# Input splits ahead of scales, an output product by channel chunks, and weight splits on GpSimd in an eight-core transformer kernel

## The chip, the cores and the metric

One Trainium2 chip, all 8 cores, one launch. Each core computes its own stretch of output rows (408 to 624 of 2048 tokens of one of two batch entries) and recomputes the history that the stretch needs, so that the cores don't talk to each other. The metric is the device time of the slowest core in microseconds. TensorE's clock has two levels here, 1.2 and 2.4 GHz; the profile gives the granted clock as a share of the higher one.

## The reference

Two modulated layers on x [2, 2048, 256]; mod is silu(c) times a weight matrix and gives shift, scale and gate vectors for each.

```python
# layer 0
h = layernorm(x) * (1 + ca) + sa;  x = x + ga * attention(h)          # 16 heads, causal
h = layernorm(x) * (1 + cb) + sb
h = silu((h @ w1.T) * s1) * ((h @ w2.T) * s2)                         # ternary weights, 256 -> 1024
h = gelu((h @ h1.T) * sh1);  h = gelu((h @ h2.T) * sh2)               # 1024 -> 1024
x = x + gb * ((h @ w3.T) * s3)                                        # 1024 -> 256
# layer 1
h = layernorm(x) * (1 + ca) + sa
x0, x1, v = split(short_conv(h @ w_in + b_in));  v = v * x1
y = causal_long_convolution(v, implicit_filter) + v * filt_bias       # per channel, 1024 taps
x = x + ga * ((y * x0) @ w_out + b_out)
h = layernorm(x) * (1 + cb) + sb
for l in range(2):                                                    # "local" layers
    h = h + local_attention(shift_token(h)) @ wo[l]                   # windows of 128, 8 heads
    t = layernorm(shift_token(h)) * lg[l] + lb[l]
    a, g = split(t @ w1[l] + b1[l])                                   # 256 -> 2 x 682
    h = h + (a * gelu(g)) @ w2[l] + b2[l]                             # 682 -> 256
x = x + gb * h
```

## The kernel before, in words

Activations lie with channels on partitions: 256 channels are DC = 2 chunks of P = 128, tokens run along the free axis. The program is a chain of blocks. In a block each engine has a hand-written list of instructions with semaphore waits, and a block ends when all engines have reached its end, so that no engine's next instruction starts before the slowest engine's last. `Weights.start` (L190) and the like issue loads on SyncE's queue (SP) ahead of the block that uses them.

Products that need float32 accuracy in few passes are made of two parts of each operand: `hi`, the value rounded to the fp32r type, and `lo`, the rest. `cut` (L550 to L552) does this on VectorE, a cast and a subtraction, and `products` (L558 to L560) multiplies hi by hi, hi by lo and lo by hi.

**Feed-forward of layer 0** (`ffn0`, L1350 on). `layernorm` "ln1" runs first in a block of its own over 4 tiles of 424 tokens and loads the first RAW = 2 weight chunks (`FfnBuffers.start`, L1343; issued at 650.03 us, where that block begins). `ffn0` then goes in two halves of TPH = 2 tiles through the pair layer (w1 and w2 together, 8 chunks), H1, H2 (8 each) and W3 (2). SyncE first issues five loads of scale vectors (L1404), then weight chunks as raw buffers come free (`w_cut`). VectorE waits for all five scales, makes three derived vectors (L1465 to L1467), splits weight chunks 0 and 1 (`cut_weights`), and splits the half's input H in four pieces (`cut_piece`, order: both tiles of channel chunk 0, then both of chunk 1). Only then it splits one chunk further for each chunk and does the gates (L1501, L1504, both reading PSUM) of what TensorE makes (L1419 to L1421) and ScalarE passes through tanh (L1453). TensorE's first product of a tile needs both channel chunks of its input. X is updated at L1510.

**Long convolution** (`long_conv`, L1723 on, and `conv_out`, L1797 on). 32 groups of 8 channels; TensorE multiplies small Toeplitz strips (L1769), ScalarE copies each group's result into Y (L1784) with channels spread over 4 partition quadrants. After each quarter (8 groups, 64 channels) ScalarE drains and issues 4 stores, one for each quadrant, to y_dram (L1792). The block ends when all 16 stores have landed. `conv_out` reads y_dram back with channels on partitions, in two token tiles of 384 with both channel chunks each (L1816), VectorE adds the filter's bias term (L1830) and multiplies by X0 (L1834), TensorE multiplies by w_out (L1847), ScalarE adds the bias (L1857), VectorE updates X (L1838). SyncE issues the loads for the local layers behind its two loads of Y, GpSimd clears buffers, and VectorE makes window masks (`local.mask`).

**Local layers** (`Local.run`). For each of two: `attn1`, during which SyncE loads the feed-forward's weights; `layernorm` over 2 tiles of 320 (first) or 312 tokens (second) on TensorE (L451, L458), VectorE (L466, L473, L477) and ScalarE (L484 to L492), GpSimd having nothing to do (the first of these two blocks begins near 1466.4 us, with TensorE's first matmul at 1466.57); and `ffn1`. The hidden size 682 makes HC = 6 chunks. ScalarE casts the `hi` of the input tile (L2357) and of the weight chunks (L2360, L2361), VectorE subtracts for `lo` (L2384; L2390, L2391): two chunks ahead of the loop, then one in each step of the first tile. TensorE waits for `w_lo` of its chunk (first product L558), then for the hidden values' split with a lag of two chunks (L2349 to L2351). Both layers share one set of raw weight buffers in `arena`.

Of the kernel before, what the change touches and what calls it, by code (L numbers as in the profile page):

```python
# [24 lines left out]
F32 = mybir.dt.float32  # L25
# [8 lines left out]
P = 128  # L34
D = 256
# [23 lines left out]
OW = 48  # L59
# [1264 lines left out]
class FfnBuffers:  # L1324


    def __init__(self, core, st):
        io = core.io
        sb = lambda n, sh, d=F32: st.enter_context(core.nc.sbuf_tensor("f0_" + n, sh, d))
        self.raw = [sb(f"raw{k}", [P, FC, P]) for k in range(RAW)]  # L1330
# [14 lines left out]
    def start(self, sp):  # L1345
        for m in range(RAW):
            self.load(sp, m)


def ffn0(core, H, W):  # L1350
# [6 lines left out]
    scales_in, scales, w_cut, x_cut, pair_ps, tanh_s, half_s, gate_s, d_ps, gelu_s, w3_ps, x_done, done_s = (  # L1357
        core.sem("f0_" + n) for n in
        "scales_in scales w_cut x_cut pair_ps tanh half gate d_ps gelu w3_ps x_done done".split())
# [5 lines left out]
    for half in range(HALVES):  # L1365
        for layer, n in (("H", DC), (PAIR_, FC), (H1, FC), (H2, FC)):
            for o in range(n):
                for t in range(TPH):
                    pieces[half, layer, o, t] = len(pieces)
# [15 lines left out]
    with ExitStack() as st:  # L1385
# [13 lines left out]
        with nc.Block() as block:  # L1399

            @block.sync
            def _(sp):
                for n, name in (("s1", "w1s"), ("s2", "w2s"), ("sh1", "h1s"), ("sh2", "h2s"), ("s3", "w3s")):
                    sp.dma_start(W.scales[n][:], io[name]).then_inc(scales_in, 16)  # L1404
# [58 lines left out]
            def _(dve):  # L1463
                dve.wait_ge(scales_in, 16 * 5)
                nc.vector.tensor_tensor(g3[:], core.mod[:, 0, GB], s3[:], ALU.mult).then_inc(done_s, 1)  # L1465
                nc.vector.scalar_tensor_tensor(s12[:], s1[:], 0.5, s2[:], ALU.mult, ALU.mult).then_inc(done_s, 1)
                nc.vector.tensor_scalar(s1h[:], s1[:], 0.5, None, ALU.mult).then_inc(scales, 1)  # L1467
                dve.wait_ge(done_s, 2)
# [15 lines left out]
                for m in range(CUT - 1):  # L1484
                    cut_weights(m)
                for m, c in enumerate(chunks):
                    if c.layer == PAIR_ and c.o == 0:
# [3 lines left out]
                        for o in range(DC):  # L1491
                            for t in range(TPH):
                                cut_piece(c.half, "H", o, t, H[:, o, WINDOW.at(c.half * TPH + t)])
                    cut_weights(m + CUT - 1)
# [44 lines left out]
def tokens_back(VB, c, tokens):  # L1539

    return backwards(VB[:, c], S - tokens.stop, tokens.stop - tokens.start)

# [180 lines left out]
def long_conv(core, R, strips, ahead):  # L1723
# [4 lines left out]
    group_done, y_sb, y_out = (core.sem("lc_" + n) for n in "group_done y_sb y_out".split())  # L1728
# [3 lines left out]
    SLOTS = D // QUADS  # L1732
    PARTS = 4
    PER_PART = strips.n // PARTS
    with ExitStack() as st:
        Rs = [st.enter_context(nc.sbuf_tensor(f"lc_R{k}", [P, STRIP, NJ], F32)) for k in range(STRIPS)]
        Y = st.enter_context(nc.sbuf_tensor("lc_Y", [P, SLOTS, OW], F32))
        with nc.Block() as block:

            @block.sync  # L1740
            def _(sp):
# [3 lines left out]
                ahead.start(sp)  # L1745

# [29 lines left out]
            def _(act):  # L1776
                for b in range(STRIPS):
                    act.sem_inc(freed[b], 1)
                dst = core.y_dram.rearrange("(s q) (m n) -> q m s n", q=QUADS, n=OW)
                for g in range(strips.n):  # L1780
# [6 lines left out]
                    if (g + 1) % PER_PART == 0:  # L1787
                        part, slots = g // PER_PART, slice((g + 1 - PER_PART) * SPS, (g + 1) * SPS)
# [7 lines left out]
def conv_out(core, VB, X0, W, local):  # L1796
# [4 lines left out]
    y_in = [core.sem(f"co_y_in{b}") for b in range(2)]  # L1801
    with ExitStack() as st:
# [3 lines left out]
        yc = [sb(f"yc{b}", [P, DC, T]) for b in range(2)]  # L1806
        z = [sb(f"z{b}", [P, DC, T]) for b in range(2)]
        y = [sb(f"y{b}", [P, DC, T]) for b in range(2)]
        at_kept = lambda u: slice(CONV.at(u).start - KEEP0, CONV.at(u).stop - KEEP0)
        with nc.Block() as block:  # L1810

            @block.sync
            def _(sp):
                for u in range(CONV.n):
                    src = core.y_dram.rearrange("(c p) t -> p c t", p=P)[:, :, u * T:(u + 1) * T]
                    sp.dma_start(yc[u][:], src).then_inc(y_in[u], 16)  # L1816
# [7 lines left out]
            def _(dve):  # L1824
                dve.wait_ge(W.loaded, W.all)
                nc.vector.tensor_tensor(gbo[:], core.mod[:, 1, GA], bo[:], ALU.mult).then_inc(gbo_s, 1)
                for u in range(CONV.n):
                    dve.wait_ge(y_in[u], 16)
                    for c in range(DC):
                        op = nc.vector.scalar_tensor_tensor(z[u][:, c], tokens_back(VB, c, CONV.at(u)), fb[:, c:c + 1], yc[u][:, c],  # L1830
                                                            ALU.mult, ALU.add)
                    op.then_inc(z_s, 1)
                    dve.wait_ge(z_s, 2 * u + 1)
                    nc.vector.tensor_tensor(z[u][:], z[u][:], X0[:, :, at_kept(u)], ALU.mult).then_inc(z_s, 1)  # L1834
# [6 lines left out]
            def _(pe):  # L1841
                pe.wait_ge(W.loaded, W.all)
                for u in range(CONV.n):
                    pe.wait_ge(z_s, 2 * (u + 1))
                    for c in range(DC):
                        for k in range(DC):
                            mm = nc.tensor.matmul(PS[:, 2 * u + c, 0:T], wo[:, k, c * P:(c + 1) * P], z[u][:, k],  # L1847
                                                  start=(k == 0), stop=(k == DC - 1))
                    mm.then_inc(o_ps, 1)
# [853 lines left out]
```

## Time and profile before

| what | us |
|---|---|
| median of 3 runs | 1699.23 |
| lowest, highest | 1698.79, 1728.99 |
| the profiled execution's own time | 1693.21 |
| its span on the slowest core (core 6) | 1691.4 |
| spans of the other cores | 1669.6 to 1688.4 |
| mean granted clock of the cores | 0.922 to 0.930 |

The span goes from the first to the last instruction of a core; 1.8 us of the execution's time lie around it. A timeline row has start, duration, engine, line and operation, the tiles written and read, the count of merged instructions, and in brackets how long the engine had idled and what ended it.

### The profile page before, as it was taken

What the parts mean: (1) busy time and instruction counts of PE and PEld (TensorE: products, weight loads), DVE (VectorE), ACT (ScalarE), POOL (GpSimd) and SP (SyncE); (2) the same over time, 40 slices, a digit from 0 to 9 for tenths busy, and PEclk for the clock granted to TensorE, in tenths of its full rate; (3) what the DMA queues carried; (4) which work ended last, traced back from release to release, by engine and by line L of the source; (5) the groups of instructions that cost most, each with busy time, mean ns of one, the idle gap of its engine ahead of it and who ended that gap; (6) DMA issues with size and microseconds to landing.
All of it is one profiled execution on the core that took longest, in us unless ns stands there. A gap on an engine that the chain in (4) does not pass through costs nothing. (4 is left out here: it accounts for less than half of the span.)

```text
span 1691.4 us, 31609 instructions; the slowest of 8 cores (1669.6 to 1691.4 us)
## 1 busy us (share of the span) xinstructions
PE 1465.4 (87%) x13140; PEld 1039.8 (61%) x13140; DVE 952.8 (56%) x1928; ACT 661.0 (39%) x1267; POOL 99.4 (6%) x162
## 2 busy tenths in 40 slices
PE   6655999999999965899998999978796789788978
PEld 2543444444444342899997999945685445485547
DVE  5545788887888215954439543376322455455546
ACT  2411666666666613211102111057332345524552
POOL 2100121212121100000000000000000000000000
PEclk9865999999999867999999999999898799999999
DMA  5351121222120021221111211020397400000000
GB/s 179 121 155 63 38 53 48 53 50 51 47 57 13 9 76 38 67 67 62 50 38 53 72 59 54 13 79 1 91 233 186 148 1 1 1 20 33 1 1 16
DMA packets 82638, 101.38 MB, mean 60 GB/s; under 512 B 21180, under 2 KB 66332, under 8 KB 80831
## 3 DMA queue, kind: packets, MB, share of 16 engines
q1 hardware_dynamic: 68222, 94.66, 19.8%
q0 software_dynamic: 9216, 2.18, 0.9%
q10 hardware_dynamic: 5090, 3.05, 0.6%
q8 instruction: 72, 1.18, 0.3%
q14 instruction: 38, 0.31, 0.1%
HBM read 85.75 MB, written 13.20 MB: 59 GB/s over the span
## 5 line engine op out<-in xcount | busy, mean ns | idle before, releaser
L1084 DVE TENSOR_REDUCE a0s_mx<-PS 128x1 f32<-128x512 f32 (+3 forms) x688 | 350.0, 563 | 95.9 <-PE PS L1139 89.2
L1114 ACT ACTIVATE a0s_PT<-PS 128x1024 f32<-128x1024 f32 (+1 forms) x208 | 201.4, 993 | 126.7 <-PE PS L1162 122.7
L1139 PE MATMUL PS<-a0s_KS,a0s_QS 49*128 49x512 f32 (+3 forms) x688 | 218.8, 435 | 26.0 <-PEq L678 13.5
L1178 PE MATMUL PS<-a0s_PT,a0s_VU 128*17 128x384 f32 (+3 forms) x1856 | 194.4, 435 | 0.8 <-ACT a0s_PT L1114 0.8
L1139 PEld LDWEIGHTS PS<-a0s_KS,a0s_QS 49*128 49x128 f32 x688 | 116.4, 202 | 97.2 <-DVE a0s_mx L1084 55.6
L1162 PE MATMUL PS<-a0s_QS,a0s_KS 51*128 51x512 f32 (+3 forms) x640 | 164.3, 421 | 11.3 <-DMA a0s_QS<-a0s_mrow 9.3
L1419 PE MATMUL PS<-f_B,f_w_hi 128*128 128x424 f32 x384 | 138.3, 360 | 22.6 <-DVE f_B L552 14.1
L1460 ACT ACTIVATE f_tmp<-PS,f_sh 128x424 f32<-128x424 f32 x64 | 39.3, 615 | 258.6 <-PE PS L1421 248.3
L1420 PE MATMUL PS<-f_B,f_w_hi 128*128 128x424 f32 x384 | 137.2, 357 | 0.0
L1421 PE MATMUL PS<-f_B,f_w_lo 128*128 128x424 f32 x384 | 137.0, 357 | 0.0
L1420 PE MATMUL PS<-f_A,f_w_hi 128*128 128x424 f32 x320 | 113.4, 354 | 0.0
L1419 PE MATMUL PS<-f_A,f_w_hi 128*128 128x424 f32 x320 | 113.4, 354 | 0.0
L1421 PE MATMUL PS<-f_A,f_w_lo 128*128 128x424 f32 x320 | 113.3, 354 | 0.0
L1162 PEld LDWEIGHTS PS<-a0s_QS,a0s_KS 51*128 51x128 f32 x640 | 89.8, 196 | 19.4 <-DMA a0s_QS<-a0s_mrow 9.9
L1419 PEld LDWEIGHTS PS<-f_B,f_w_hi 128*128 128x128 f32 x384 | 72.9, 190 | 29.9 <-issue 25.8
L1769 PE MATMUL PS<-strip,lc_R 128*16 128x48 f32 x4608 | 81.6, 238 | 10.4 <-DMA strip<-kpad 7.4
L1769 PEld LDWEIGHTS PS<-strip,lc_R 128*16 128x16 f32 x4608 | 77.8, 105 | 14.2 <-issue 13.4
L1137 PEld LDWEIGHTS PS<-above,lower 64*128 64x128 bf16 x448 | 25.4, 96 | 87.7 <-DVE a0s_mx L1084 74.7
L1053 POOL DMA_DIRECT2D o_dram<-a0s_O x64 | 68.3, 1131 | 184.5 <-ACT a0s_O L1102 184.5
L1137 PE MATMUL PS<-above,lower 64*128 64x128 bf16 x448 | 66.6, 232 | 8.7 <-DVE a0s_mx L1084 8.7
L1421 PEld LDWEIGHTS PS<-f_B,f_w_lo 128*128 128x128 f32 x384 | 72.8, 190 | 1.9
L1420 PEld LDWEIGHTS PS<-f_B,f_w_hi 128*128 128x128 f32 x384 | 72.8, 190 | 1.7
(250 smaller groups left out, 2441.6 us busy)
## 6 DMA issues: line engine op xcount, KB each, us to landing
strip<-kpad SPq DMA_DIRECT2D x32, 600.0 KB, 7.0
f_raw<-in_h SPq DMA_DIRECT2D x32, 512.0 KB, 3.5
a0s_QS<-q_parts SPq DMA_DIRECT2D x29, 256.0 KB
k_parts<-a0p_parts SPq DMA_DIRECT2D x16, 256.0 KB, 3.1
q_parts<-a0p_parts SPq DMA_DIRECT2D x8, 512.0 KB, 6.0
f_raw<-in_w SPq DMA_DIRECT2D x16, 256.0 KB, 2.6
a0s_KS<-k_parts SPq DMA_DIRECT2D x29, 128.0 KB
a0s_QS<-q_parts SPq DMA_DIRECT2D x29, 128.0 KB
```

Of the source, the lines that this page charges most:

```text
L1053: pool.dma_start(dst[:, i0:], src[:, i0:]).then_inc(o_out[h % 2], 16)
L1084: nc.vector.tensor_reduce(mx[h % 2][:, q, 2 * j + half:2 * j + half + 1], ps[:, 0:width(q, j, half)], AX_X, ALU.max).then_inc(p1_read, 1)
L1114: nc.scalar.activation(pt[:, :, lo:(qc + 1) * T0], PS[:, at:at + 2, lo - qc * T0:T0], ACT.Exp).then_inc(exp_done, 1)
L1137: nc.tensor.matmul(ps[:, w - P:w], core.lower2[tile(half, HALF), part], core.above2[tile(half, HALF), part], start=(part == 0), stop=True, ...
L1139: nc.tensor.matmul(ps[:, 0:w], QS[h % RING][tile(half, STK), q * P:(q + 1) * P], KS[h % RING][tile(half, STK), j * T0:j * T0 + w], start=n ...
L1162: nc.tensor.matmul(ps, KS[h % RING][tile(half, AUG), m * P:(m + 1) * P], QS[h % RING][tile(half, AUG), lo:(qc + 1) * T0], start=not diag, ...
L1178: mm = nc.tensor.matmul(PS[32 * g:32 * g + HD0 + 1, OB, i0 * P:T0], VU[h % RING][:, kt], probs[:, g, i0:], start=(kt == 0), stop=(kt >= ends),
L1419: nc.tensor.matmul(out, w_hi, x_hi[:, k, cols(t)], start=(k == 0), stop=False)
L1420: nc.tensor.matmul(out, w_hi, x_lo[:, k, cols(t)], start=False, stop=False)
L1421: mm = nc.tensor.matmul(out, w_lo, x_hi[:, k, cols(t)], start=False, stop=(k == n_k - 1))
L1460: nc.scalar.activation(tmp[p % TMP][:], PS[:, DENSE_BANK + i % 4, 0:T], ACT.Gelu, scale=sh[:, c.o:c.o + 1]).then_inc(gelu_s, 1)
L1769: mm = nc.tensor.matmul(PS[32 * q:32 * q + NI, b, i * OW:(i + 1) * OW], Rs[b][:, c, j0:j0 + NI], strips.buf[b][:, c, r:r + OW, lag], start ...
```

## The change

Three separate edits.

1. `ffn0`: the five scale loads are issued by SyncE in the norm's block. VectorE splits weight chunk 0, then the input pieces tile by tile, then waits for the scales and makes the derived vectors, then splits chunks 1 and 2.

```diff
 class FfnBuffers:
     def start(self, sp):
         for m in range(RAW):
             self.load(sp, m)
+        for n, name in (("s1", "w1s"), ("s2", "w2s"), ("sh1", "h1s"), ("sh2", "h2s"), ("s3", "w3s")):
+            sp.dma_start(self.scales[n][:], self.io[name]).then_inc(self.scales_in, 16)
...
             def _(dve):
-                dve.wait_ge(scales_in, 16 * 5)
-                nc.vector.tensor_tensor(g3[:], ...
+                def make_scales():
+                    dve.wait_ge(W.scales_in, 16 * 5)
+                    nc.vector.tensor_tensor(g3[:], ...
...
-                for m in range(CUT - 1):
-                    cut_weights(m)
+                cut_weights(0)
                 for m, c in enumerate(chunks):
                     if c.layer == PAIR_ and c.o == 0:
...
-                        for o in range(DC):
-                            for t in range(TPH):
+                        for t in range(TPH):
+                            for o in range(DC):
                                 cut_piece(c.half, "H", o, t, H[:, o, WINDOW.at(c.half * TPH + t)])
+                    if m == 0:
+                        make_scales()
+                        for k in range(1, CUT - 1):
+                            cut_weights(k)
                     cut_weights(m + CUT - 1)
```

2. `long_conv` and `conv_out`: Y and its store semaphores (one for each channel chunk) outlive the convolution's block, which no longer waits for the stores. Of the last quarter's four stores SyncE issues two. `conv_out` loads, weights and multiplies by channel chunk instead of by token tile; TensorE's outer loop is over the input chunk k, with all four accumulators open.

```diff
                 ahead.start(sp)
+                sp.wait_ge(y_sb, Y_PARTS)
+                store(sp, Y_PARTS - 1, range(QUADS // 2, QUADS))
...
-                        for q in range(QUADS):
-                            act.dma_start(dst[q, :, slots], Y[32 * q:32 * q + NI, slots]).then_inc(y_out, 16)
-                act.wait_ge(y_out, 16 * QUADS * PARTS)
+                        store(act, part, range(QUADS // 2 if part == Y_PARTS - 1 else QUADS))
...
-                for u in range(CONV.n):
-                    src = core.y_dram.rearrange("(c p) t -> p c t", p=P)[:, :, u * T:(u + 1) * T]
-                    sp.dma_start(yc[u][:], src).then_inc(y_in[u], 16)
+                for c in range(DC):
+                    sp.wait_ge(y_out[c], 16 * QUADS * Y_PARTS // DC)
+                    src = core.y_dram.rearrange("(c p) t -> p c t", p=P)[:, c]
+                    sp.dma_start(yc[:, c], src).then_inc(y_in[c], 16)
                 local.load(sp)
...
+                for c in range(DC):
+                    dve.wait_ge(y_in[c], 16)
+                    nc.vector.scalar_tensor_tensor(z[:, c], tokens_back(VB, c, ...), fb[:, c:c + 1],
+                                                   yc[:, c], ALU.mult, ALU.add).then_inc(z_s, 1)
+                    dve.wait_ge(z_s, 2 * c + 1)
+                    nc.vector.tensor_tensor(z[:, c], z[:, c], X0[:, c, kept_tokens], ALU.mult).then_inc(z_s, 1)
...
+                for k in range(DC):
+                    pe.wait_ge(z_s, 2 * (k + 1))
+                    for u in range(CONV.n):
+                        for c in range(DC):
+                            mm = nc.tensor.matmul(PS[:, 2 * u + c, 0:T], wo[:, k, c * P:(c + 1) * P], z[:, k, tile(u)],
                                                   start=(k == 0), stop=(k == DC - 1))
```

3. `ffn1`: GpSimd makes both parts of the weights, chunks 0 to 2 in the norm's block, 3 to 5 in the feed-forward's. ScalarE's and VectorE's `cut_weights` go.

```diff
+class Ffn1Parts:
...
+    def cut(self, pool, chunks):
+        nc, w1, w2, chunk = self.nc, self.W.buf["w1"], self.W.buf["w2"], self.chunk
+        pool.wait_ge(self.W.loaded, self.W.all)
+        for x in chunks:
+            for k in range(DC):
+                nc.gpsimd.tensor_copy(chunk(self.w1[0], x)[:, k], chunk(w1, x)[:, k])
+            nc.gpsimd.tensor_copy(self.w2[0][:, x], w2[:, x]).then_inc(self.w_hi, 1)
+            pool.wait_ge(self.w_hi, x + 1)
+            for k in range(DC):
+                nc.gpsimd.tensor_tensor(chunk(self.w1[1], x)[:, k], chunk(w1, x)[:, k], chunk(self.w1[0], x)[:, k].bitcast(F32), ALU.subtract)
+            nc.gpsimd.tensor_tensor(self.w2[1][:, x], w2[:, x], self.w2[0][:, x].bitcast(F32), ALU.subtract).then_inc(self.w_lo, 1)
+CUT_IN_NORM = 3
...
+            @block.gpsimd
+            def _(pool):
+                parts.cut(pool, range(CUT_IN_NORM, HC))
...
                 cut_tile(0)
                 act.wait_ge(W.loaded, W.all)
-                for x in range(CUT_AHEAD):
-                    cut_weights(x)
...
                               lambda c: lgb[:, layer, 0, c:c + 1], lambda c: lgb[:, layer, 1, c:c + 1], None,
+                              pool_work=lambda pool: parts.cut(pool, range(CUT_IN_NORM)))
```

## Rows read from the trace of the kernel before

**Rows 1.** The page: busy time, share of the span and instructions of TensorE

```profile
PE 1465.4 (87%) x13140; PEld 1039.8 (61%) x13140; DVE 952.8 (56%) x1928; ACT 661.0 (39%) x1267; POOL 99.4 (6%) x162
```

**Rows 2.** The timeline where the feed-forward of layer 0 begins

```profile
669.51 0.33 SPq L1404 DMA_DIRECT2D f_s<-in_w1s  x1
...
673.35 0.16 DVE L1465 TENSOR_TENSOR f_g<-mod,f_s 128x2 f32<-128x2 f32 x1 [4.10 <-DMA f_s<-in_w3s]
...
675.75 0.37 DVE L550 CAST f_B<-H 128x424 fp32r<-128x424 f32 x1
...
676.90 0.69 PE L1419 MATMUL PS<-f_B,f_w_hi 128*128 128x424 f32 x1 [11.06 <-DVE f_B L552]
```

**Rows 3.** The timeline of VectorE in the first gates of the pair layer

```profile
682.33 0.66 DVE L1504 SCALAR_TENSOR_TENSOR f_tmp<-f_hf,f_s,PS 128x424 f32<-128x424 f32 x1 [0.90 <-PE PS L1421]
...
684.48 0.59 DVE L1501 SCALAR_TENSOR_TENSOR f_hf<-f_th,PS 128x424 f32<-128x424 f32 x1 [0.44 <-ACT f_th L1453]
...
687.80 0.59 DVE L1501 SCALAR_TENSOR_TENSOR f_hf<-f_th,PS 128x424 f32<-128x424 f32 x1
...
693.35 0.59 DVE L1501 SCALAR_TENSOR_TENSOR f_hf<-f_th,PS 128x424 f32<-128x424 f32 x1
```

**Rows 4.** Windows: length, busy us (count) by engine, granted clock, DMA share, GB/s

```profile
676.90:682.90 6.00, 5.64 (x15) 4.79 (x16) 4.73 (x10) 0.61 (x1) 0.00 (x0) 0.50 0.33 92
682.90:690.00 7.10, 7.10 (x39) 6.96 (x38) 6.34 (x13) 1.84 (x3) 0.00 (x0) 0.99 0.10 36
```

**Rows 5.** The timeline of VectorE where the second half begins

```profile
894.36 0.59 DVE L1501 SCALAR_TENSOR_TENSOR f_hf<-f_th,PS 128x424 f32<-128x424 f32 x1
```

**Rows 6.** The timeline from the convolution's last stores to its last update

```profile
1292.33 1.83 ACTq L1792 DMA_DIRECT2D y_dram<-lc_Y  x4
1296.29 0.89 SPq L1816 DMA_DIRECT2D co_yc<-y_dram  x2
...
1301.07 1.15 DVE L1830 SCALAR_TENSOR_TENSOR co_z<-VB,co_fb,co_yc 128x384 f32<-128x384 f32 x2 [4.57 <-DMA co_yc<-y_dram]
...
1303.36 7.54 PE L1847 MATMUL PS<-co_z,co_wo 128*128 128x384 f32 x16 [12.13 <-DVE co_z L1834]
...
1312.19 0.96 DVE L1838 TENSOR_TENSOR X<-X,co_y 128x768 f32<-128x768 f32 x1 [1.48 <-ACT co_y L1857]
```

**Rows 7.** The timeline of the first local layer, from the norm's tail on

```profile
1472.07 0.89 DVE L473 TENSOR_TENSOR ln_xc<-ln_xc,ln_rs 128x320 f32<-128x320 f32 x2 [2.19 <-ACT ln_rs L492]
...
1474.64 0.80 DVE L477 TENSOR_SCALAR H<-ln_xc,arena 128x320 f32<-128x320 f32 x2
...
1476.49 0.82 DVE L2384 TENSOR_TENSOR f_h_lo<-H,f_h_hi 128x640 fp32r<-128x640 f32 x1 [1.05 <-ACT f_h_hi L2357]
...
1478.64 0.61 PE L558 MATMUL PS<-f_h_hi,f_w_hi 128*128 128x320 f32 x1 [6.59 <-DVE f_w_lo L2391]
```

**Rows 8.** Groups by form: busy, mean ns, idle before it and its releaser

```profile
L558 PE MATMUL PS<-f_h_hi,f_w_hi 128*128 128x312 f32 x40 | 13.8, 346 | 6.8 <-DVE f_w_lo L2391 6.8
L558 PE MATMUL PS<-f_h_hi,f_w_hi 128*128 128x320 f32 x40 | 13.3, 333 | 7.9 <-DVE f_w_lo L2391 7.9
```

**Rows 9.** GpSimd's instructions and one of VectorE's: timeline, and groups by form

```profile
7.75 0.69 DVE L389 SCALAR_TENSOR_TENSOR ft_arg<-ft_turns,ft_arg 128x512 f32<-128x512 f32 x1
...
7.82 0.77 POOL L289 TENSOR_SCALAR_AFFINE_SELECT below<-below 64x128 bf16<-64x128 bf16 x1
...
9.73 0.29 POOL L289 TENSOR_SCALAR_AFFINE_SELECT below<-below 64x128 bf16<-64x128 bf16 x1
...
108.01 1.48 POOL L1033 COPY a0s_VU<-VV 128x272 f32<-128x272 f32 x4 [51.60 <-POOLq L678]
...
251.97 0.90 POOL L1033 COPY a0s_VU<-VV 128x272 f32<-128x272 f32 x1
...
L1044 POOL TENSOR_TENSOR a0s_mparts<-a0s_neg,a0s_coarse 128x16 f32<-128x16 f32 x16 | 3.4, 213 | 0.0
L1043 POOL CAST a0s_mparts<-a0s_coarse 128x16 f32<-128x16 bf16 x16 | 3.1, 197 | 1.0
```

More of the change, by code:

```diff
@@ L1356, in ffn0 @@
     TPH = WINDOW.n // HALVES
-    scales_in, scales, w_cut, x_cut, pair_ps, tanh_s, half_s, gate_s, d_ps, gelu_s, w3_ps, x_done, done_s = (
+    scales, w_cut, x_cut, pair_ps, tanh_s, half_s, gate_s, d_ps, gelu_s, w3_ps, x_done, done_s = (
         core.sem("f0_" + n) for n in
-        "scales_in scales w_cut x_cut pair_ps tanh half gate d_ps gelu w3_ps x_done done".split())
+        "scales w_cut x_cut pair_ps tanh half gate d_ps gelu w3_ps x_done done".split())
     chunks = W.chunks
@@ L1366, in ffn0 @@
         for layer, n in (("H", DC), (PAIR_, FC), (H1, FC), (H2, FC)):
-            for o in range(n):
-                for t in range(TPH):
-                    pieces[half, layer, o, t] = len(pieces)
+            for o, t in [(o, t) for t in range(TPH) for o in range(n)] if layer == "H" else [(o, t) for o in range(n) for t in range(TPH)]:
+                pieces[half, layer, o, t] = len(pieces)
     before = {PAIR_: ("H", DC), H1: (PAIR_, FC), H2: (H1, FC), W3: (H2, FC)}
@@ L1720, in conv_out_weights, with long_conv @@
         ("fb", [P, DC], [(WHOLE, io["h_fb"])])])
-def long_conv(core, R, strips, ahead):
+def long_conv(core, R, strips, ahead, Y, y_out):
     nc, PS = core.nc, core.PS
-    group_done, y_sb, y_out = (core.sem("lc_" + n) for n in "group_done y_sb y_out".split())
+    group_done, y_sb = (core.sem("lc_" + n) for n in "group_done y_sb".split())
+    dst = core.y_dram.rearrange("(s q) (m n) -> q m s n", q=QUADS, n=OW)
     staged = [core.sem(f"lc_staged{k}") for k in range(STRIPS)]
@@ L1731, in long_conv, with store @@
     SPS = STRIP // QUADS
-    SLOTS = D // QUADS
-    PARTS = 4
-    PER_PART = strips.n // PARTS
+    PER_PART = strips.n // Y_PARTS
     with ExitStack() as st:
         Rs = [st.enter_context(nc.sbuf_tensor(f"lc_R{k}", [P, STRIP, NJ], F32)) for k in range(STRIPS)]
-        Y = st.enter_context(nc.sbuf_tensor("lc_Y", [P, SLOTS, OW], F32))
+        def store(queue, part, quads):
+            slots = slice(part * PER_PART * SPS, (part + 1) * PER_PART * SPS)
+            for q in quads:
+                queue.dma_start(dst[q, :, slots], Y[32 * q:32 * q + NI, slots]).then_inc(y_out[2 * part // Y_PARTS], 16)
         with nc.Block() as block:
@@ L1800, in conv_out @@
     gbo_s, z_s, o_ps, o_sb, x_done = (core.sem("co_" + n) for n in "gbo z o_ps o_sb x_done".split())
-    y_in = [core.sem(f"co_y_in{b}") for b in range(2)]
+    y_in = [core.sem(f"co_y_in{c}") for c in range(DC)]
     with ExitStack() as st:
@@ L1805, in conv_out @@
         gbo = sb("gbo", [P, DC])
-        yc = [sb(f"yc{b}", [P, DC, T]) for b in range(2)]
-        z = [sb(f"z{b}", [P, DC, T]) for b in range(2)]
+        yc, z = (sb(n, [P, DC, CONV.n * T]) for n in ("yc", "z"))
         y = [sb(f"y{b}", [P, DC, T]) for b in range(2)]
-        at_kept = lambda u: slice(CONV.at(u).start - KEEP0, CONV.at(u).stop - KEEP0)
+        kept_tokens = slice(CONV.start - KEEP0, CONV.start + CONV.n * T - KEEP0)
+        tile = lambda u: slice(u * T, (u + 1) * T)
         with nc.Block() as block:
@@ L1842, in _ @@
                 pe.wait_ge(W.loaded, W.all)
[L1843 to L1847, printed above, removed]
+                for k in range(DC):
[3 more added lines that the diff above has]
+                            mm = nc.tensor.matmul(PS[:, 2 * u + c, 0:T], wo[:, k, c * P:(c + 1) * P], z[:, k, tile(u)],
                                                   start=(k == 0), stop=(k == DC - 1))
-                    mm.then_inc(o_ps, 1)
+                        if k == DC - 1:
+                            mm.then_inc(o_ps, 1)
             @block.scalar
@@ L2297, in ffn1 @@
         sb = lambda n, sh, d=F32: st.enter_context(nc.sbuf_tensor(tag + n, sh, d))
-        w1, w2, b1, b2 = (W.buf[n] for n in "w1 w2 b1 b2".split())
+        b1, b2, w1_parts, w2_parts, w_lo = W.buf["b1"], W.buf["b2"], parts.w1, parts.w2, parts.w_lo
         gl = [sb(f"gl{k}", [P, T]) for k in range(2)]
@@ L2504, in run @@
                     W = self.ffn_w[layer]
+                    parts = Ffn1Parts(core, inner, layer, W)
                     H = inner.enter_context(nc.sbuf_tensor(f"H{3 + layer}", [P, DC, tiles.n * tiles.w], F32))
@@ L2557, in program @@
                     conv_inputs(core, H, VB, X0, R, W, strips)
-                long_conv(core, R, strips, out_w)
-                conv_out(core, VB, X0, out_w, local)
+                Y = st.enter_context(nc.sbuf_tensor("lc_Y", [P, D // QUADS, OW], F32))
+                y_out = [core.sem(f"lc_y_out{c}") for c in range(DC)]
+                long_conv(core, R, strips, out_w, Y, y_out)
+                conv_out(core, VB, X0, out_w, local, y_out)
         local.run()
```

66 lines of the change are left out of this document (24 added, 42 removed).

## The prediction

> **What bounds the kernel now.** I read the page first. TensorE is busy for 87% of the span [rows 1], so the kernel as a whole is TensorE's, but the change touches no matmul of that majority. It touches four short places where stages meet, so I read the timeline around each: what ends TensorE's idle time there, and which engine sets the pace afterwards. A change of 2% would be 34 us (and 2% is about what a measurement of this kernel can tell from no change); the four places together last less than that, so the working is about single microseconds.
>
> - *Start of the feed-forward of layer 0.* The block begins near 669.3 us; SyncE issues five small scale loads from 669.51 and VectorE's first instruction waits 4.10 us for the last one, until 673.35 [rows 2]. TensorE starts at 676.90, after 11.06 us of idling [rows 2]. After that VectorE waits twice for TensorE and ScalarE (0.90 and 0.44 us) and from 684.48 on has no gap at all: two pieces take 693.35 - 687.80 = 5.55 us [rows 3]. TensorE needs 24 matmuls for these, 39 of which take 7.1 us at the high clock [rows 4], so 4.4 us: the pair phase is VectorE's.
> - *Start of its second half.* VectorE splits the four input pieces and a weight chunk one after the other and goes into the first gate at 894.36 with no idle ahead of it [rows 5].
> - *Convolution's output.* ScalarE issues the last four stores of Y from 1292.33 to 1294.16, the next block begins with the load of Y at 1296.29, VectorE gets it at 1301.07, TensorE starts at 1303.36 after 12.13 us idle, and the last update of X ends at 1313.15 [rows 6].
> - *The two local feed-forwards.* The norm's VectorE tail ends at 1475.44; the low half of H is ready at 1477.31; TensorE starts at 1478.64, held by the split weights [rows 7]. Waits for split weights sum to 7.9 us in the first layer and 6.8 in the second [rows 8]: 6.59 and about 6.5 at the start, 1.3 and 0.3 for a later chunk.
>
> **Scales and first inputs (feed-forward 0).** The five loads move into the norm's block, on SyncE's queue behind two weight loads issued there; nothing else is in that queue and the norm's block begins 19.5 us ahead of this one, so they land in its cover. They cost nothing; without that cover they would cost the 4.10 us again. VectorE's new order is: split of weights 0, four input pieces, scales, splits 1 and 2, first gate. One split of 512 columns is about 1.07 us and one input piece 0.93: 673.35 to 675.75 holds the scales and two splits, 2.40 us [rows 2]. From 669.3: weights at 670.4, pieces at 671.3, 672.2, 673.2 and 674.1, scales 674.5, splits 675.6 and 676.7. TensorE starts at about 671.3 instead of 676.90. It was at half clock (0.50) for 6.0 us after its start; at the full one a matmul takes 7.1 / 39 = 0.18 us [rows 4], so 0.36 at half, and 12 matmuls of the first item end near 675.7: ready before VectorE asks at 676.7. The second item ends near 679.0, about when VectorE has finished the first (2.3 us). VectorE's second item thus starts near 679.1 instead of 684.48: 5.3 us earlier, and as VectorE sets the pace from here, all of it is kept. Bounds: 3.6 if TensorE's low clock makes the waits of 0.90 and 0.44 us come back, 5.8 if everything fits. I take 5.3.
>
> The third weight load is released by the first split, at 670.4 rather than 674.7, and is needed at 675.6; it has over 5 us. The same reordering in the second half gives TensorE its second chunk of tile 0 one piece (0.93 us) sooner, but VectorE has no gap there [rows 5] and it sets the pace: 0. At most 0.9.
>
> **Convolution's output.** Removed: the wait for all stores inside the convolution's block. Issuing four stores took ScalarE 1.83 us [rows 6]; now ScalarE and SyncE issue two each side by side, 0.9 us. The block can end near 1293.4, and SyncE loads channel chunk 0 (its stores are long done) at about 1293.8. The last store was issued by 1294.16 and all had landed before 1296.29, so landing takes under 2.1 us; now the last one is issued by 1293.3 and landed by 1295.1. The load of chunk 1 takes the 4.78 us of 1296.29 to 1301.07 [rows 6] and is in at 1299.9. VectorE: chunk 0 from 1298.6, two instructions of 768 columns (1.0 and 0.96 by the rows of the same total size), ready at 1300.6; chunk 1 at 1302.6. TensorE: 16 records took 7.54 us from 1303.36 [rows 6]; now they start at 1300.6, 8 of k=0 and 8 of k=1, at low clock first as before, and end at about 1308.3. ScalarE and VectorE behind TensorE stay the same, except that the first tile's results come 1.2 us later relative to TensorE's start, since no tile is complete before k=1; both tiles' outputs then follow each other. I put the last update at 1310.6 against 1313.15: 2.5 us gained. The weights and masks of the local layers, queued behind the new wait on SyncE, are issued 1.2 us earlier than now; nobody waits for them. Bounds: 0 (if the load of chunk 1 suffers from being issued right behind its stores) and 3.7.
>
> **GpSimd splits the weights.** Per chunk three copies and three subtractions of 256 columns. The trace has neither, so I go by the nearest rows. Four copies of 272 columns took 1.48 us, 0.36 from start to start; a cast of 16 columns 0.197, so 0.83 ns a column: 0.345 for 256. A subtraction of 16 took 0.213, 16 ns more than the cast, so the second input adds 1 ns a column: 0.61 for 256 [rows 9]. A chunk is 3 x 0.345 + 3 x 0.61 + 0.1 for two waits = 2.95 us; three chunks 8.9. They start with the norm, near 1466.4, and would end at 1475.3, exactly with VectorE's tail. The upper row is a copy of 272 that took 0.90 us behind DMA issues [rows 9]: with 0.5 us more for each instruction a chunk is 6.0 us.
>
> They don't run alone. Beside VectorE's instruction with two SBUF inputs (7.75, 0.69 us) a GpSimd instruction that takes 0.29 us at 9.73 took 0.77 and ended only when VectorE's had [rows 9]. VectorE's tail in the norm has 8 instructions of that kind or with SBUF on both sides, 3.4 us [rows 7]. Adding these and taking off what fits beside them (0.14 each), GpSimd ends at 1466.4 + 8.9 + 3.4 - 1.1 = 1477.6, and the block 2.1 us later than now. Bounds: 0 and, with the slow row, 11.
>
> The Trainium skill says the same more sharply (SBUF — State Buffer, section SBUF: two separate sides): the port pair shared by VectorE and GpSimd is an exclusive lock held for the whole instruction. The trace agrees for GpSimd as the loser, 0.77 against 0.29 us; with nothing hidden beside it the delay would be 3.4 us instead of 2.1. The skill also advises against elementwise work on GpSimd (GPSIMD Engine Reference, section 3.1), with 4497 ns for a two-input operation on 2048 columns; by that an estimate for 256 columns is 0.74 us, not 0.65, and each layer's norm would end another 0.8 us later.
>
> Gained: TensorE no longer waits for split weights at the start of the block, but for the low half of H, 1.33 us sooner [rows 7]; I take 1.0, as VectorE's subtraction meets GpSimd. The later stall goes too (1.3 and 0.3). Chunk 3 is needed after 42 matmuls of 320 columns, scaled from [rows 4] 0.27 us each at the low clock for the first 12 and 0.14 then, 7.4 us after TensorE's start and 9 into the block; GpSimd has it after 3 to 4. The others follow at 3 to 3.5 us against TensorE's 18 x 0.14 = 2.5 and stay ahead. I leave 0.2 for VectorE's hidden-layer splits beside GpSimd. Layer one: 2.1 - 1.0 - 1.3 + 0.2 = 0; layer two: 2.1 - 1.0 - 0.3 + 0.2 = +1.0. Together 1.0 us lost. Bounds: -4.2 and +22.
>
> **Sum.** -5.3 - 2.5 + 1.0 = -6.8 us. Against the profiled execution's own 1693.2 us (span 1691.4) that is 1686.4. The median of the runs is 1699.2, 6 us above that execution; I apply the same difference and predict 1692.
>
> **The rivals.**
> - *GpSimd's lane decides, slower than before.* If GpSimd's instructions cost what the slow copy suggests, three chunks and the contention take 20.3 us, the norm's block ends 11.2 us late and the last chunk another 2: +21 to +23 for both layers, and with the 7.8 gained elsewhere about 1714. It turns the sign from about 4.2 us a chunk, where each layer loses 3.9. For it: the norm's block is a barrier for all engines and it is only 9 us long. Against: the clean copies took half, and nothing issues DMAs from GpSimd here. Chance 0.12.
> - *GpSimd is free.* No contention to speak of, each layer gains 2.3 and 1.3 us: -7.8 - 3.6 = -11.4, 1688. For it: VectorE's instruction of 0.69 us was not stretched in [rows 9]. Against: its partner was. Chance 0.18.
> - *The idle only moves.* Low clock stretches the first items of feed-forward 0 (3.6 gained), chunk 1 of Y lands late (0.5 gained) and the norms lose 1 each: -2, 1697. Chance 0.15.
> - *The change doesn't do what it says* (the scales or Y are late through some queue after all): 1699. Chance 0.03.
>
> **Chances and range.** The forecast, about 1688 to 1696 in itself, has 0.52. Run to run differences of the before kernel (1693 to 1699) belong in the range as well. The range 1681 to 1704 leaves out the far part of the first rival and extremes on the fast side. No case but the worst of the first rival comes near 34 us: faster by over 2% 0.01, within 2% 0.98, slower 0.01.
>
> **What would show it.** Right: TensorE's first matmul of feed-forward 0 some 5 us earlier relative to the block, VectorE's wait of 4.10 us gone; the load of Y's chunk 0 issued within 1 us of ScalarE's last issue; in the two norm blocks GpSimd ending last, 1 to 3.5 us after VectorE, copies near 0.4 us and subtractions near 0.65. Wrong: subtractions of a microsecond, VectorE's tail in the norm doubled, waits of TensorE for split weights beyond chunk 0, or a pair phase whose VectorE has new gaps.

## The result and the profile after

The changed kernel takes 1689.2 us (median of 18 runs, lowest 1686.8) against 1697.2 us of the kernel before on the same chips. The ratio is 0.9954 with a 95% interval of 0.9943 to 0.9965, so 5.9 to 9.7 us were gained, some 7.8. Forecast were 6.8 us and 1692 us. In some runs the cores of one die have a lower granted clock and take longer; ratios and intervals leave those runs out. In the profiled execution (1686.8 us, slowest core again core 6) the span is 1685.0 us and the page says:

```profile
PE 1462.3 (87%) x13140; PEld 1039.6 (62%) x13140; DVE 947.5 (56%) x1890; ACT 652.2 (39%) x1243; POOL 139.3 (8%) x234
```

GpSimd has 72 instructions and 40 us more than in [rows 1], VectorE and ScalarE a little less; TensorE is as before. A difference of spans says little here: stages that the change doesn't touch differ by 6 us and more from core to core (from the last update of the convolution's output to TensorE's start in the first local feed-forward, 160 to 166 us on the cores of the kernel before). So I marked off every stage by instructions that both kernels have and took the mean over the eight cores of the profiled execution. Where the code of a stage is the same in two kernels, these means agree within 0.02 to 0.3 us; for the convolution's output, in which transfers lie, within 0.5 us.

| stage | from, to | before | after | forecast |
|---|---|---|---|---|
| feed-forward 0, first half | last instruction of the norm to the first update of X | 205.73 | 200.76: -4.97 | -5.3 |
| its second half | first to last update of X | 226.30 | -0.09 | 0 |
| convolution's output | last copy of Y to last update of X | 19.51 | 16.45: -3.06 | -2.5 |
| local layer one, norm and feed-forward | end of the attention to the end of the layer | 50.16 | +0.51 | 0 |
| local attention of layer two | the stage between | 121.60 | -0.68 | none |
| local layer two, norm and feed-forward | as layer one | 49.96 | -0.08 | +1.0 |

These sum to -8.4 us, within the interval of the measured time.

**Start of feed-forward 0.** The timeline of core 6, with TensorE's first matmul and VectorE (some rows), answers to [rows 2, 3]:

```profile
669.22 0.69 PE L1419 MATMUL PS<-f_B,f_w_hi 128*128 128x424 f32 x1 [6.30 <-DVE f_B L552]
...
671.76 0.16 DVE L1466 TENSOR_TENSOR f_g<-mod,f_s 128x2 f32<-128x2 f32 x1
...
674.17 0.59 DVE L1505 SCALAR_TENSOR_TENSOR f_hf<-f_th,PS 128x424 f32<-128x424 f32 x1
...
676.42 0.59 DVE L1505 SCALAR_TENSOR_TENSOR f_hf<-f_th,PS 128x424 f32<-128x424 f32 x1
```

The first instruction on the scales has no bracket any more: they were there. TensorE idles 6.30 us instead of 11.06. The two gates are 2.25 us apart with no bracket at either, where the kernel before had 0.23 and 0.44, and the 0.90 of [rows 3] between them. TensorE starts after the first piece in both kernels: its first three matmuls read channel chunk 0 alone, and only the rest of the product needs chunk 1. Counted from the end of the norm, in means over the cores, TensorE starts at 2.90 us instead of 7.51, the first gate at 7.85 instead of 11.44, the second at 10.10 instead of 15.04; the difference of the second, 4.94, is still there at the end of the half.

**Convolution's output.** The timeline of core 6 answers to [rows 6]:

```profile
1288.63 0.83 SPq L1749 DMA_DIRECT2D y_dram<-lc_Y  x2
1288.68 0.85 ACTq L1749 DMA_DIRECT2D y_dram<-lc_Y  x2
1289.94 2.00 SPq L1829 DMA_DIRECT2D co_yc<-y_dram  x2
...
1294.40 1.02 DVE L1842 SCALAR_TENSOR_TENSOR co_z<-VB,co_fb,co_yc 128x768 f32<-128x768 f32 x1 [4.24 <-DMA co_yc<-y_dram]
...
1296.56 7.88 PE L1858 MATMUL PS<-co_z,co_wo 128*128 128x384 f32 x16 [9.00 <-DVE co_z L1845]
1296.75 1.02 DVE L1842 SCALAR_TENSOR_TENSOR co_z<-VB,co_fb,co_yc 128x768 f32<-128x768 f32 x1 [0.34 <-DMA co_yc<-y_dram]
...
1305.73 0.96 DVE L1849 TENSOR_TENSOR X<-X,co_y 128x768 f32<-128x768 f32 x1 [0.19 <-ACT co_y L1869]
```

The stores are issued in half the time on two queues, and Y's load is issued 1.3 us after them instead of 4. TensorE starts at the first chunk and is not stopped by the second. Over the cores the load goes out 2.8 us sooner after the last copy of Y (1.57 for 4.35), TensorE 3.1 (7.45 for 10.52), the end 3.1.

**Norm of the first local layer.** VectorE's tail and GpSimd beside it, core 6, answering to [rows 7, 9]:

```profile
1460.26 0.73 POOL L2318 CAST f_w_hi<-arena 128x256 fp32r<-128x256 f32 x2 [168.62 <-SPq L502]
...
1461.43 1.42 POOL L2322 TENSOR_TENSOR f_w_lo<-arena,f_w_hi 128x256 fp32r<-128x256 f32 x2
...
1463.47 0.75 POOL L2318 CAST f_w_hi<-arena 128x256 fp32r<-128x256 f32 x2
...
1465.79 1.55 DVE L473 TENSOR_TENSOR ln_xc<-ln_xc,ln_rs 128x320 f32<-128x320 f32 x2 [2.19 <-ACT ln_rs L492]
1467.37 0.88 DVE L477 TENSOR_SCALAR H<-ln_xc,arena 128x320 f32<-128x320 f32 x2
1468.18 1.61 DVE L473 TENSOR_TENSOR ln_xc<-ln_xc,ln_rs 128x320 f32<-128x320 f32 x2
...
1468.59 1.78 POOL L2322 TENSOR_TENSOR f_w_lo<-arena,f_w_hi 128x256 fp32r<-128x256 f32 x2
...
1469.82 1.50 DVE L477 TENSOR_SCALAR H<-ln_xc,arena 128x320 f32<-128x320 f32 x2
...
1470.34 0.80 POOL L2323 TENSOR_TENSOR f_w_lo<-arena,f_w_hi 128x256 fp32r<-128x256 f32 x1
```

Ahead of that tail a chunk takes GpSimd 3.21 us (1460.26 to 1463.47), though VectorE's L466, with one input in PSUM, runs beside it and keeps its 0.89 us. The third, beside VectorE's tail, takes 4.2, and VectorE's pairs that took 0.89 and 0.80 take up to 1.61 and 1.50. GpSimd ends at 1471.14, VectorE at 1471.32: the two end the block together. TensorE then starts at 1473.42, 7.65 us after its last work, released by the low half of H.

### The profile page after: what moved, and what is told of

It reads as the page before. It is cut to its first block and busy times, and to the rows that moved or that the text cites. A ratio compares the mean times of both kernels' runs of the same rounds, so it can differ in the third digit from the quotient of the medians.

```text
span 1685.0 us, 31618 instructions; the slowest of 8 cores (1669.9 to 1685.0 us)
## 1 busy us (share of the span) xinstructions
PE 1462.3 (87%) x13140; PEld 1039.6 (62%) x13140; DVE 947.5 (56%) x1890; ACT 652.2 (39%) x1243; POOL 139.3 (8%) x234
## 3 DMA queue, kind: packets, MB, share of 16 engines
q10 hardware_dynamic: 4546, 2.95, 0.6%
## 5 line engine op out<-in xcount | busy, mean ns | idle before, releaser
L1162 PE MATMUL PS<-a0s_QS,a0s_KS 51*128 51x512 f32 (+3 forms) x640 | 164.2, 420 | 11.9 <-DMA a0s_QS<-a0s_mrow 10.1
```

What stands on the lines that cost most here:

```text
L1162: nc.tensor.matmul(ps, KS[h % RING][tile(half, AUG), m * P:(m + 1) * P], QS[h % RING][tile(half, AUG), lo:(qc + 1) * T0], start=not diag, ...
```

## The experiments

All are variants of the two kernels; stages are means over eight cores against the kernel before.

**Without the GpSimd part.** The feed-forwards are those of before, the other two edits stay (the call sites; `ffn1` and its `cut_weights` are also as before):

```
-    parts = Ffn1Parts(core, inner, layer, W)
-                  pool_work=lambda pool: parts.cut(pool, range(CUT_IN_NORM)))
-    ffn1(core, layer, dst, H, W, parts, self.zero_edge)
+    ffn1(core, layer, dst, H, W, self.zero_edge)
```

> The first two edits alone, the weight splits of the local feed-forwards back on ScalarE and VectorE. Theory (GpSimd's part is about neutral, its late norm block given back by TensorE's missing waits): the two local feed-forward stages are as before, 50.2 and 50.0 us from the norm's start to the last update, so 0.5 slower in layer two and 0.5 faster in layer one than the changed kernel; ff0's first half 5.2 and the convolution's output 3.1 shorter than before; total 8 us under before. Rival (the relief of ScalarE and VectorE is a good part of the gain): 2 us or more slower than the changed kernel in these two stages, total 5 to 6 under before.

Measured: 1687.7 us, ratio 0.9975 (0.9947 to 1.0003). Feed-forward 0 from the norm's end to its first update is 4.95 us shorter, convolution's output 3.41, the two local layers -0.01 and -0.08, the attention of layer two +0.07. The time alone, 4 us under before with an interval of 9 us, is as near to the rival's 5 to 6 as to the theory's 8. The stages decide: the two local layers are as before, where the rival wanted them 2 us slower than in the changed kernel. The gain lies in the first two edits.

**The GpSimd part alone, on the kernel before** (the call sites; `Ffn1Parts` comes with them).

```
+    parts = Ffn1Parts(core, inner, layer, W)
+                  pool_work=lambda pool: parts.cut(pool, range(CUT_IN_NORM)))
+    ffn1(core, layer, dst, H, W, parts, self.zero_edge)
```

> The third edit alone on the kernel before. Theory: the local feed-forward stages change by +0.5 and -0.1, all others by nothing; total within 1 us of before. Rival (the relief pays): 2 us or more faster. Rival (contention costs more in sum than the two stages show): 2 us or more slower.

Measured: 1693.0 us, ratio 1.000 (0.9973 to 1.0026). Layer one +0.29, layer two -0.16, the attention between them -0.70: half a microsecond in all, below what the time shows. Both rivals, 2 us or more either way, fall. The attention between the layers, for which the theory had nothing, is 0.6 to 0.7 us shorter on average in all seven kernels with GpSimd's splits and not in the two without.

**Two chunks in the norm instead of three.**

```
-CUT_IN_NORM = 3
+CUT_IN_NORM = 2
```

> The changed kernel with two of six weight chunks split in the norm's block instead of three. Theory (the norm's block waits for GpSimd, 10.9 us against VectorE's 9.1): GpSimd ends near 6.7 us into the block, VectorE's tail loses most of its stretching, the block ends 1.8 us sooner in each layer, chunk 2 is ready 4 us into the next block against 7 needed; each local feed-forward stage 1.8 shorter than in the changed kernel, total 3.6 less. Rival (the contention only moves into the feed-forward's block and the splits reach TensorE late): VectorE's subtraction of H and a wait of TensorE for chunk 2 take it back, 0 to 1 us.

Measured: 1682.3 us, ratio 0.9927 (0.9902 to 0.9951). Layer one is 1.97 us shorter than before, layer two 1.27: 2.5 and 1.2 below the changed kernel. The sum is the theory's 3.6, but neither layer is its 1.8. VectorE's tail ends 1.50 us sooner in both, and TensorE starts 1.50 and 1.19 us sooner. The other 1.0 us of layer one is the clock: in the first 9 us after TensorE's start the granted clock was at its lower level for 3.4 us with two chunks and for 5.6 with three (4.7 and 4.7 in layer two). TensorE has no wait for split weights, so the rival falls.

**One chunk in the norm.**

```
-CUT_IN_NORM = 3
+CUT_IN_NORM = 1
```

> The changed kernel with one weight chunk split in the norm's block. Theory: the norm's VectorE tail is as before GpSimd's work (3.4 us); chunk 1 is ready 3.6 us into the next block against 5.1 needed, chunk 2 at 6.9 to 7.2 against 6.9: stages 1.8 to 2.2 shorter than in the changed kernel, with a wait of TensorE for chunk 2 of at most 0.4. Rival (the splits come late): waits of TensorE of 1 us or more for chunks 1, 2 and 3, and nothing gained on the changed kernel.

Measured: 1686.5 us, ratio 0.9956 (0.9925 to 0.9987), layers +0.38 and +0.24. Over the two layers nothing is gained on the changed kernel, as the rival says, but the waits are not where it put them: on core 6 there is none for chunks 1 and 2, and 1.02, 0.74 and 0.32 us for chunks 3 to 5. The theory was right as far as it went, to chunk 2, and did not ask for the later ones. The norm costs nothing here, but TensorE then waits for GpSimd, which shares the block with VectorE's gates. The groups by form of the layer's first matmul (layer one), with one chunk and then with two, core 6:

```profile
L558 PE MATMUL PS<-f_h_hi,f_w_hi 128*128 128x320 f32 x40 | 13.6, 341 | 7.3 <-DVE f_h_lo L2416 5.5 <-POOL f_w_lo L2323 1.8
```

```profile
L558 PE MATMUL PS<-f_h_hi,f_w_hi 128*128 128x320 f32 x40 | 13.3, 334 | 6.1 <-DVE f_h_lo L2416 6.1
```

The row in [rows 8] had 7.9 us of waits for VectorE's splits. The windows show the whole cost. They are the first 18.00 us from TensorE's start in layer one: before, changed, two chunks, one chunk.

```profile
1478.64:1496.64 18.00, 16.66 (x102) 15.97 (x102) 12.85 (x34) 7.54 (x16) 0.00 (x0) 0.91 0.00 1
```

```profile
1473.42:1491.42 18.00, 17.72 (x102) 17.10 (x102) 9.22 (x19) 3.99 (x8) 7.62 (x15) 0.84 0.00 1
```

```profile
1467.74:1485.74 18.00, 17.69 (x108) 17.04 (x108) 10.32 (x19) 3.99 (x8) 11.62 (x21) 0.90 0.00 1
```

```profile
1460.41:1478.41 18.00, 15.91 (x92) 14.79 (x93) 9.11 (x16) 3.47 (x7) 15.65 (x27) 0.89 0.00 1
```

The changed kernel's TensorE is a microsecond busier than before but has begun the same 102 matmuls, at a mean clock of 0.84 for 0.91. With two chunks it begins 108, with one, stopped by GpSimd, 92.

**The old order of scales, weight splits and inputs on VectorE in feed-forward 0**, with the scales still loaded early and the four pieces still tile by tile:

```
-                cut_weights(0)
+                make_scales()
+                for m in range(CUT - 1):
+                    cut_weights(m)
...
-                    if m == 0:
-                        make_scales()
-                        for k in range(1, CUT - 1):
-                            cut_weights(k)
```

> The changed kernel, but VectorE's order in feed-forward 0 is that of before: scales, splits of weight chunks 0 and 1, then the four input pieces (the five scale loads stay early, in the norm's block). Theory: the 4.10 us wait for the scales is most of the gain and the order a smaller part. With the scales at hand VectorE does scales 0.3, two splits 2.1, pieces 3.7, so TensorE starts about 1.3 us later than with the new order (the scales and one split ahead of the inputs), and the first half of feed-forward 0 is 3.9 to 4.3 us shorter than before (changed kernel: 5.25); kernel time 1 us over the changed one. Rival A: the order is worth nothing, since VectorE has the same instructions to do before its first gate either way: 5.2 us shorter. Rival B: the order is worth most, since TensorE's first item at the low clock is what VectorE's first gate waits for: less than 3 us shorter. Other stages as in the changed kernel.

Measured: 1684.6 us, ratio 0.994 (0.9922 to 0.9958). From the norm's end, TensorE starts at 4.23 us (changed: 2.90), the first gate at 7.84 (7.85), the second at 10.53 (10.10); the first update of X is 4.54 us sooner than before, against 4.97. My theory put it at 3.9 to 4.3, rival A at 5.2, and it lies between, because the cores differ. On four the second gate is at 10.1, as in the changed kernel; on four at 10.8 to 11.4, with waits. VectorE on core 7 of this kernel:

```profile
675.10 0.66 DVE L1506 SCALAR_TENSOR_TENSOR f_tmp<-f_hf,f_s,PS 128x424 f32<-128x424 f32 x1 [0.49 <-PE PS L1421]
...
677.56 0.59 DVE L1503 SCALAR_TENSOR_TENSOR f_hf<-f_th,PS 128x424 f32<-128x424 f32 x1 [0.75 <-ACT f_th L1453]
```

What parts the cores is when the granted clock rose, read from the distance of TensorE's matmuls falling from 0.35 to 0.19 us: 2.9 us after its start on the four without a wait, 4.7 to 6.1 on the others. In the changed kernel it rose after 2.9 to 6.1 us too, and no core waits. So putting the first pieces ahead of the scales and the second split is cover against a slow start, worth 0.43 us on average over these eight cores. The order of the four pieces among themselves stayed new in this run; what it is worth no run shows.

**Waiting for the stores inside the convolution's block again**, with the stores still on two queues and the output by channels:

```
                         store(act, part, range(QUADS // 2 if part == Y_PARTS - 1 else QUADS))
+                for c in range(DC):
+                    act.wait_ge(y_out[c], 16 * QUADS * Y_PARTS // DC)
```

> The changed kernel, but ScalarE waits inside the convolution's block again until all stores of Y have landed, as before; stores are still divided over two queues and the output is still multiplied by channel chunks. Theory: the removed wait is the larger part. The block then ends when the last store has landed, about 1.2 to 1.7 us later than in the changed kernel, and the load of chunk 0 no longer goes ahead: convolution's output 1.2 to 1.9 us shorter than before (changed kernel: 3.06 shorter). Rival A: chunk 1's load is what TensorE waits for, and it has to wait for the stores in any case, so the wait inside the block costs only the block's change-over: 2.6 us shorter than before or more. Rival B: the wait was all of it, chunks are worth nothing: within 0.5 us of before. Other stages as in the changed kernel.

Measured: 1686.9 us, ratio 0.9946 (0.9917 to 0.9975); convolution's output 1.29 us shorter than before, the theory's range. The timeline of core 6:

```profile
1280.96 0.83 SPq L1749 DMA_DIRECT2D y_dram<-lc_Y  x2
...
1284.46 0.82 SPq L1831 DMA_DIRECT2D co_yc<-y_dram  x2
```

The load is issued 3.5 us after the stores. In means from the last copy of Y it goes out at 3.77 us (before 4.35, changed 1.57), and the end is at 18.22 (19.51, 16.45). So of the 3.06 us the removed wait is 1.77. Five more kernels have the changed kernel's code in this stage and are 3.1 to 3.5 us shorter than before, so 1.8 to 2.3 us is as close as the figure gets. Of the 1.29 us that are left, the load is issued 0.58 sooner, with the stores on two queues, and 0.7 lies after the load's issue. That may be the division by channels or the transfers themselves; no run parts them. The theory had the load only 1.2 to 1.7 us later than in the changed kernel, and it is 2.20 later; rival A (2.6 us shorter or more) and rival B (within 0.5 us of before) both fall.

**Two chunks in the norm, once more on another chip.**

> The same kernel as norm_2_chunks (two chunks instead of three split by GpSimd in the norm's block), on another chip. Theory: each norm's block ends before GpSimd's third chunk would have, and the third is still ahead of TensorE, so the first local feed-forward stage (norm and feed-forward) is 1.5 to 2.3 us shorter than before, the second 0.8 to 1.5 us, and the time is 2 to 4 us below that of the changed kernel (ratio to before about 0.993). Rival: the gain was scatter between runs; both stages lie within 0.5 us of those of the changed kernel (+0.5 and -0.1 against before) and the ratio is 0.995.

Measured: 1681.6 us, ratio 0.9925 (0.9906 to 0.9944), layers -1.92 and -1.29. It repeats. Its interval touches that of the changed kernel at one end only; the two stages, which repeat to 0.05 us between the two chips, settle that it is the faster one. The lower level after TensorE's start in layer one repeats too, with 3.5 us for the 3.4 of the first chip.

## Why the prediction was right, and where it missed

The time was right: 6.8 us forecast, 7.8 measured with an interval that holds the forecast. The forecast's case is the one that came, but several of its terms missed, and not all in one direction: the first two edits gave 8.1 us for 7.8, and the GpSimd part, forecast at +1.0, gave +0.4 in its two layers and -0.7 in a stage for which the forecast had no term. That the sum is within 1 us of the forecast is in part luck.

- *Feed-forward 0 (-5.3, measured -4.97; -5.18 on core 6, whose rows the forecast used).* The mechanism is the one argued, the late scales and then the two waits of VectorE: 3.59 us of it is there at the first gate, the other 1.35 at the second. TensorE's start came 4.76 us sooner on core 6, not 5.6, since I let VectorE begin at 669.3, right behind its tail, and after the change its first instruction follows the tail by 0.67 us. I spread the gain over scales and order without parting them; with the old order all but 0.43 us is still there, from the scales and, as far as it counts, the order of the pieces.
- *Second half (0, measured -0.09).* As argued from [rows 5].
- *Convolution's output (-2.5, measured -3.06; -2.9 on core 6).* The mechanism as argued, two terms too small. From the last copy of Y on core 6 the load goes out at 1.54 us instead of 4.29, 2.75 sooner (2.5 assumed), and VectorE has chunk 0 another 4.46 us later, where I took 4.78. So TensorE starts 3.2 us sooner instead of 2.76. It began at the low clock, as before.
- *GpSimd's price (2.95 us a chunk, measured 3.21).* The cast was right (0.34 from start to start), the subtraction 0.69 instead of 0.61. The Trainium skill (GPSIMD Engine Reference, section 3.1) gave an estimate of 0.74 by its 4497 ns for 2048 columns; the trace's single instruction lasts 0.73 (L2323). Start to start it takes 0.69, still a little nearer to that estimate than to my 0.61 from two 16-column rows.
- *The norm block (+2.1, measured +2.16 and +2.24).* The sum was right and the mechanism only half. I had GpSimd alone lose, and end 1 to 3.5 us after VectorE. In fact VectorE lost 2.2 us and GpSimd 1.2 (3 x 3.21 from 1460.26 would end at 1469.9, and it ended at 1471.14). Together that is 3.4 us, as much as the tail's own 3.37: the 1.1 us that I took off for overlap was wrong, what one engine doesn't lose the other does. Two chunks bear this out: there GpSimd overlaps only VectorE's first pair of multiplications (0.89 us), VectorE loses 0.65 and GpSimd 0.3. Of the signs that I named for being wrong, the doubled tail came two thirds of the way (5.53 us). The Trainium skill (SBUF — State Buffer, section SBUF: two separate sides) says that whichever engine is first holds the ports and the other blocks; the stretched rows on both sides agree. With one chunk in the norm the tail isn't stretched (its end at 9.63 us after the attention, as before), with two by 0.65, with three by 2.16.
- *Start of TensorE in the layers (-1.0 each of the norm's 2.1).* Measured: 12.83 to 13.89 and 12.67 to 13.82 us after the attention, so +1.06 and +1.15 for my +1.1.
- *After TensorE's start (-1.1 and -0.1, measured -0.54 and -1.23).* This is the step that failed. It took the stalls for split weights at what their brackets say, 1.3 and 0.3, and it had no term for the clock. The stalls are gone, and were worth more, as here in layer two of the kernel before:

```profile
1656.04 0.31 PE L560 MATMUL PS<-f_h_hi,f_w_lo 128*128 128x312 f32 x1
1656.63 0.41 PE L558 MATMUL PS<-f_h_hi,f_w_hi 128*128 128x312 f32 x1 [0.28 <-DVE f_w_lo L2391]
```

  The bracket has 0.28 us, but the second matmul starts 0.59 after the first, 0.45 later than one that doesn't wait. Counted from start to start, TensorE's stalls after its first matmul are 1.5 us shorter in layer one and 0.8 in layer two (means over cores). The clock moved the layers apart. These windows are the first 9 us from TensorE's start, layers one and two before, then layers one and two of the changed kernel, core 6:

```profile
1478.64:1487.64 9.00, 7.66 (x41) 7.40 (x42) 5.52 (x15) 3.88 (x8) 0.00 (x0) 0.83 0.01 2
1650.10:1659.10 9.00, 8.72 (x41) 8.47 (x42) 5.30 (x15) 3.90 (x9) 0.00 (x0) 0.68 0.01 2
```

```profile
1473.42:1482.42 9.00, 9.00 (x44) 9.00 (x45) 3.35 (x7) 1.80 (x4) 7.62 (x15) 0.69 0.00 0
1644.79:1653.79 9.00, 9.00 (x47) 9.00 (x48) 3.98 (x8) 1.78 (x4) 7.59 (x15) 0.73 0.01 2
```

  In means over the cores the lower level lasted 3.5 us before and 5.6 after in layer one, 5.6 before and 4.7 after in layer two. At half speed that is 1.0 us lost and 0.4 gained. Stalls and clock together give -0.4 and -1.2, within 0.15 us of what was measured; nothing is left of the 0.2 that I charged for VectorE beside GpSimd.
- *The attention of layer two (no term, -0.68).* The clock again, by all that the traces show. TensorE's first four matmuls in it, before and after, core 6:

```profile
1517.39 2.04 PE L2062 MATMUL PS<-arena 128*128 128x256 f32 x4 [2.57 <-PEq L2501]
```

```profile
1511.73 1.10 PE L2074 MATMUL PS<-arena 128*128 128x256 f32 x4 [2.59 <-PEq L2523]
```

  The idle time ahead is the same and the work is the same; they run at the low level before and at the high one after. But these four don't decide the stage: on core 3 of the kernel before they take 1.10 us too, and its attention is the longest of the eight, 122.10 us. What goes with the length is the whole time at the lower level. The first 10 us of the stage on core 6, before and after:

```profile
1515.87:1525.87 10.00, 7.78 (x27) 5.97 (x28) 3.50 (x8) 3.65 (x7) 0.00 (x0) 0.66 0.59 219
```

```profile
1510.19:1520.19 10.00, 7.76 (x30) 6.39 (x31) 4.09 (x10) 3.65 (x7) 0.00 (x0) 0.83 0.61 219
```

  Before, and without GpSimd's splits, the lower level lasts 6.7 to 6.8 us on each core and the stage 121.5 to 122.1. In the changed kernel it lasts 3.4 us on six cores, where the stage takes 120.7 to 120.8, and 6.5 on two, with 121.4. The other kernels with the splits show the same two groups. Why the clock rises sooner on most cores there I can't say.

Of the rivals, GpSimd's lane deciding the time fell with the first clean chunk (3.21 us, where 4.2 was the turning point). GpSimd free fell with the stretched tail. Of the idle that only moves one part of three was near: with the old order a long low clock brings VectorE's waits back, with the new one it doesn't. And the change did what it says: the wait of 4.10 us is gone.

## What to carry to other kernels

Work given to an idle engine inside a barrier block costs nothing only until that block's critical tail; past it both engines stretch, and their losses add up to the part of the tail that the work overlaps. So size it as the least overlap with the tail that still feeds the consumer: here two chunks (ratio 0.993) beat three (0.995; the stretch) and one (0.996; TensorE waits). And price a stall from start to start of the waiting engine's instructions, not by its bracket. A small load or a wait that everything behind a block boundary hangs on is worth more than the reordering beside it: the early scales, with the order of the pieces, 4.5 of 5 us, the stores' wait about 2 of 3.

## What the runs showed of the hardware

- VectorE is not safe beside GpSimd: a pair of multiplications with two SBUF inputs went from 0.89 to 1.61 us and a pair with one SBUF tile as input from 0.80 to 1.50 beside GpSimd's subtractions, but to 0.88 beside its casts. The 640-column subtraction L2416 went from 0.82 to 1.00 us.
- How long TensorE's clock stays at its lower level after a start differs from 2.8 to 6.6 us, and the idle time before does not decide it: after 6.5 to 6.6 us of idling it was 3.5 us in layer one and 5.6 in layer two of the kernel before (means over cores). Part of it is scatter (2.8 to 6.1 us from core to core at the start of feed-forward 0 in one execution of the changed kernel), and part goes with the kernel. In layer one, kernels with three chunks in the norm had 5.1 to 5.6 us on average in four executions, with two chunks 3.4 and 3.5, without GpSimd's splits 3.5 and 3.7. Differences of 1 us between variants can come from this alone, as in both local layers.
